# W1's first two tiles loaded by halves of the contraction, W0's chunks split in halves, 22 products of zeros at the start, and gap-free odd tokens

### What is the reference?

```python
# layer 0: one adapter per sequence (b), 8 sequences of 256 tokens
x1 = x  + x  @ W0.T + bias0 + 2 * (x @ A0[id]) @ B0[id]
# layer 1: 8 experts of rank 16, two chosen per token
logits = x1 @ Wr.T + 5 * one_hot(language_id)
gates  = softmax of the two largest logits, zero elsewhere
y = x1 + x1 @ W1.T + 2 * sum_e gates[e] * (x1 @ A1[e].T) @ B1[e].T
```

### What does the change do?

W1's tiles 0 and 1 held 128 rows each with the whole contraction; now tile u holds all 256 rows of the first stage with half of the contraction, chunks 0 to 3 (u = 0) or 4 to 7 (u = 1). So tile 1 is loaded after W0's chunk 2 instead of after chunk 0, and chunk 0 is multiplied by all 256 columns at once instead of twice by 128. Each chunk of W0, not the first alone, is copied and subtracted in two halves, with a signal for each, and VectorE subtracts a chunk right behind its addition. GpSimd clears `b0w` first of all, and TensorE multiplies 22 times these zeros (512 columns, bank 7) before the first stage. The odd tiles' tokens lie in rows 0 and 1 of `w1_hi`, 1,024 columns each without gaps.

```diff
         def w1_place(u):
-            return (0, 2)[u] if u < 2 else KT + u
+            return (0, 4)[u] if u < 2 else KT + u
         def w0_place(k):
-            return k + 2 if k else 1
+            return k + 1 if k < 3 else k + 2
...
         def w1_source(u):
+            if u < 2:
+                return turned(u)[:, :].rearrange("p (b k j) -> p b k j", b=2 * 4, k=KT // 2)
             if u == OT + 1:
                 return turned(u)[:, 0:KT * 32].rearrange("p (k j) -> p k j", k=KT)[:, :, 0:E]
             return by_chunk(turned(u)[:, :])
         def w1_target(w, u):
+            if u < 2:
+                return w[:, u * KT // 2:(u + 1) * KT // 2, 0:F].rearrange("p k (b j) -> p b k j", b=2 * 4)
...
-        def w0_halves(k):
-            return (slice(0, KT // 2), slice(KT // 2, KT)) if k == 0 else (slice(0, KT),)
+        W0_HALVES = (slice(0, KT // 2), slice(KT // 2, KT))
...
         BW_BANKS = (0, 1, 2)
+        WARM_UP, WARM_BANK = 22, 7
...
         def x_parts(s):
-            return (xT_hi[:, :, :], xT_lo[:, :, :]) if s == 0 else (w1_hi[:, :, 0:P], w1_hi[:, :, P:2 * P])
+            if s == 0:
+                return xT_hi[:, :, :], xT_lo[:, :, :]
+            return tuple(w1_hi[:, row, 0:D].rearrange("p (k n) -> p k n", k=KT) for row in range(2))
...
         def load_w1(queue, u, groups=ALL):
+            if u < 2:
+                for a in groups:
+                    first = D // 4 * a + D // 8 * u
+                    queue.dma_start(raw(w1_place(u))[32 * a:32 * a + 32, :].rearrange("j (b n) -> j b n", b=2 * 4),
+                                    w1[0:F, first:first + D // 8].rearrange("(b j) n -> j b n", j=32)
+                                    ).then_inc(raw_in[w1_place(u) % len(RAW)], 16)
+                return
...
             load_w1(sp, 0, NEAR)
             load_w0(sp, 0, NEAR)
-            load_w1(sp, 1, NEAR)
-            load_w0(sp, 1)
+            load_w0(sp, 1, NEAR)
             sp.dma_start(adapters[0:1, :], adapter_ids.rearrange("(a b) -> a b", a=1)).then_inc(ids_in, 16)
             for slot in range(2):
                 sp.sem_inc(out_stored[slot], 16)
-            for k in range(2, KT):
+            load_w0(sp, 2)
+            load_w1(sp, 1)
+            load_w0(sp, 3)
+            for k in range(4, KT):
                 raw_free(w0_place(k))
                 load_w0(sp, k)
...
+            nc.gpsimd.memset(b0w[:, :].bitcast(F32), 0.0).then_inc(b0w_cleared, 1)
+            pool.wait_ge(b0w_cleared, 1)
             link(nc.gpsimd.memset(ident[:, :], 0.0))
...
-            nc.gpsimd.memset(b0w[:, :].bitcast(F32), 0.0).then_inc(b0w_cleared, 1)
-            pool.wait_ge(b0w_cleared, 1)
             x_low(0, 0)
...
-            for u in range(2):
-                pe.wait_ge(w1_lo_done, u + 1)
+            pe.wait_ge(b0w_cleared, 1)
+            for _ in range(WARM_UP):
+                nc.tensor.matmul(ps[:, WARM_BANK, 0:BANK], b0w[:, 0:P], b0w[:, 0:BANK], start=True, stop=True)
+            for k in range(KT):
+                if k % (KT // 2) == 0:
+                    pe.wait_ge(w1_lo_done, 1 + k // (KT // 2))
                 for m in range(KT):
-                    if u == 0 and m % (KT // 2) == 0:
-                        pe.wait_ge(w0_lo_done, 1 + m // (KT // 2))
-                    three(ps[:, m // 2, m % 2 * F + u * P:m % 2 * F + (u + 1) * P], *w0_part(m, 0), w1_hi[:, 0, w1_columns(u)],
-                          w1_lo[:, 0, w1_columns(u)], first=(u == 0 and m % 2 == 0), last=(u == 0), shared=(u == 1 or m % 2 == 1))
-            for k in range(1, KT):
-                pe.wait_ge(w0_lo_done, k + 2)
-                for m in range(KT):
+                    if m % (KT // 2) == 0:
+                        pe.wait_ge(w0_lo_done, 2 * k + 1 + m // (KT // 2))
                     last = three(ps[:, m // 2, m % 2 * F:(m % 2 + 1) * F], *w0_part(m, k), w1_hi[:, k, 0:F], w1_lo[:, k, 0:F],
-                                 first=False, shared=True)
+                                 first=(k == 0 and m % 2 == 0), last=(k == KT - 1), shared=(m % 2 == 1))
                     if k == KT - 1 and m % 2 == 1:
                         last.then_inc(first_summed, 1)
...
             def w0_high(k):
                 act.wait_ge(w0_one, k + 1)
-                for ms in w0_halves(k):
+                for ms in W0_HALVES:
                     copy(w0_target(0, k)[:, ms], w0_source(k)[:, ms]).then_inc(w0_hi_done, 1)
...
             load_w1(act, 0, FAR)
             load_w0(act, 0, FAR)
-            load_w1(act, 1, FAR)
+            load_w0(act, 1, FAR)
             w1_high(0)
-            w0_high(0)
+            for k in range(3):
+                w0_high(k)
             w1_high(1)
-            for k in range(1, KT):
+            for k in range(3, KT):
                 w0_high(k)
             for u in range(2, W1_LOADS):
                 w1_high(u)
...
             def w0_low(k):
-                for h, ms in enumerate(w0_halves(k)):
-                    dve.wait_ge(w0_hi_done, k + 2 if k else h + 1)
+                for h, ms in enumerate(W0_HALVES):
+                    dve.wait_ge(w0_hi_done, 2 * k + h + 1)
                     nc.vector.tensor_tensor(out=w0_target(1, k)[:, ms], in0=w0_source(k)[:, ms],
                                             in1=w0_target(0, k)[:, ms].bitcast(F32), op=ALU.subtract).then_inc(w0_lo_done, 1)
...
             w0_add_one(0)
             w1_low(0)
             w0_low(0)
+            w0_add_one(1)
+            w0_low(1)
+            w0_add_one(2)
+            w0_low(2)
             w1_turn(1)
-            w0_add_one(1)
+            w0_add_one(3)
             w1_low(1)
-            for k in range(2, KT):
+            w0_low(3)
+            for k in range(4, KT):
                 w0_add_one(k)
-                w0_low(k - 1)
+                w0_low(k)
             w1_turn(2)
-            w0_low(KT - 1)
             for u in range(3, W1_LOADS):
                 w1_turn(u)
```

More of the change, by code:

```diff
@@ L248, in raw_free @@
                     if w0_place(k) == earlier:
-                        sp.wait_ge(w0_lo_done, k + 2)
+                        sp.wait_ge(w0_lo_done, 2 * k + 2)
             def slot_id(b):
@@ L704, in w1_add_one @@
                 group = slice(32 * (u // 2), 32 * (u // 2) + 32)
-                first = raw(w1_place(u))[group, P * (u % 2):P * (u % 2) + 32]
-                diagonal = bass.AP(tensor=first.tensor, offset=first.offset,
-                                   ap=[list(first.ap[0]), [D // 4 + 32, 4], [1, 32]])
+                start, row = (D // 2 * u, D // 8) if u < 2 else (P * (u % 2), D // 4)
+                first = raw(w1_place(u))[group, start:start + 32]
+                diagonal = bass.AP(tensor=first.tensor, offset=first.offset, ap=[list(first.ap[0]), [row + 32, 4], [1, 32]])
                 one = ident[group, group].rearrange("p (a n) -> p a n", a=1).to_broadcast([32, 4, 32])
```

### Where does the old version spend its time?

One profiled execution on the slowest core, in us unless ns is written; L12 is line 12 of the kernel. 1 busy time (PEld: TensorE's weight loads), 2 busy tenths in 40 slices (PEclk: granted clock), 3 DMA queues, 4 the chain that ended last, 5 costly groups with the idle time before them and its releaser, 6 DMA issues.

```text
span 381.5 us, 6029 instructions
## 1 busy us (share of the span) xinstructions
PE 367.5 (96%) x2120; PEld 338.2 (89%) x2120; DVE 154.1 (40%) x432; ACT 91.0 (24%) x200; POOL 51.0 (13%) x61
## 2 busy tenths in 40 slices
PE   0999999999999999999999999999999999999995
PEld 0999998899888898998988989989989989899894
DVE  3769969981001254222233333332341350351220
ACT  3444421131110341211312222132113122131121
POOL 2000000000020012220320320311212022032000
PEclk9999999999999999999999999999999999999999
DMA  7999450001041001023221321411511611421101
GB/s 219 238 226 221 88 127 0 0 20 37 2 162 49 3 8 54 26 63 108 67 86 73 99 85 56 117 62 50 146 55 31 170 57 31 134 93 31 55 39 71
DMA packets 30359, 31.05 MB, mean 81 GB/s; under 512 B 12006, under 2 KB 26378, under 8 KB 30346
## 3 DMA queue, kind: packets, MB, share of 16 engines
q1 hardware_dynamic: 29674, 30.10, 29.3%
q10 hardware_dynamic: 672, 0.79, 0.7%
HBM read 21.29 MB, written 9.58 MB: 81 GB/s over the span
## 4 chain that ended last, share of the span: by engine, by line
PE 96%; DMA 1%; DVE 1%; ACTq 0%; ACT 0%; issue 0%
PE ps L392 23%; PE ps L394 22%; PE ps L393 22%; PE ps L438 6%; PE ps L437 6%; PE ps L480 6%; PE ps L440 6%; DMA stage<-in_L_cond_W 1%; PE ps L472 1%; PE ps L435 1%; PE ps L467 1%; PE ps L458 0%; PE ps L471 0%; PE ps L462 0%; PE ps L537 0%; DVE w_lo L724 0%
## 5 line engine op out<-in xcount | busy, mean ns | idle before, releaser
L392 PE MATMUL ps<-w_hi,w0m 128*128 128x256 f32 (+3 forms) x216 | 73.1, 339 | 9.7 <-DVE w0m L737 9.7
L394 PE MATMUL ps<-w_hi,w0m 128*128 128x256 f32 (+3 forms) x216 | 72.6, 336 | 0.0
L393 PE MATMUL ps<-w_lo,w0m 128*128 128x256 f32 (+3 forms) x216 | 72.5, 336 | 0.0
L392 PEld LDWEIGHTS ps<-w_hi,w0m 128*128 128x128 f32 x216 | 43.6, 202 | 11.8 <-DVE w_lo L724 9.7
L364 POOL TENSOR_TENSOR xT_lo<-stage,xT_hi 128x512 fp32r<-128x512 f32 x16 | 20.7, 1296 | 200.0 <-ACT xT_hi L585 198.8
L393 PEld LDWEIGHTS ps<-w_lo,w0m 128*128 128x128 f32 x216 | 43.6, 202 | 2.2
L394 PEld LDWEIGHTS ps<-w_hi,w0m 128*128 128x128 f32 x216 | 43.6, 202 | 2.1
L773 DVE SCALAR_TENSOR_TENSOR h_nat<-ps,h_part 128x16 f32<-128x16 f32 x16 | 2.8, 175 | 72.5 <-ACT h_part L585 72.5
L585 ACT ACTIVATE w_hi<-stage 128x512 fp32r<-128x512 f32 (+2 forms) x26 | 19.1, 763 | 53.8 <-PE ps L472 34.0
L768 DVE STREAM_TRANSPOSE stage<-stage 128x1024 f32<-128x1024 f32 x16 | 19.9, 1242 | 26.4 <-DMA stage<-in_x 26.4
L364 POOL TENSOR_TENSOR w_hi<-stage,w_hi 128x512 fp32r<-128x512 f32 x16 | 20.6, 1288 | 67.2 <-ACT w_hi L585 66.0
(11 more groups left out here) (125 smaller groups left out, 756.3 us busy)
## 6 DMA issues: line engine op xcount, KB each, us to landing
stage<-in_x SPq DMA_DIRECT2D x64, 128.0 KB, 2.9
out_y<-stage SPq DMA_DIRECT2D x15, 512.0 KB, 2.7
stage<-in_L_cond_W SPq DMA_DIRECT2D x58, 128.0 KB, 7.0
b0w<-bw_scratch SPq DMA_DIRECT2D x32, 72.5 KB, 2.3
bw_scratch<-stage SPq DMA_DIRECT2D x2, 512.0 KB, 3.0
stage<-in_L_cond_W ACTq DMA_DIRECT2D x6, 128.0 KB, 4.8
stage<-in_L_cond_A SPq DMA_DIRECT2D x4, 128.0 KB, 6.9
stage<-in_L_cond_lora_Bs SPq DMA_DIRECT2D x8, 64.0 KB, 2.0
```

Of the source, the lines that this page charges most:

```text
L392: nc.tensor.matmul(out_, x_hi, w_hi, start=first, stop=False, skip_group_check=shared)
L393: nc.tensor.matmul(out_, x_hi, w_lo, start=False, stop=False, skip_group_check=shared)
L394: return nc.tensor.matmul(out_, x_lo, w_hi, start=False, stop=last, skip_group_check=shared)
```

### What were the times without the change?

| what | before |
|---|---|
| time, median of 3 runs | 384.23 us (382.88 to 384.24) |
| the profiled execution: its own time, its span | 383.34 us, 381.5 us |
| busy share of the span | TensorE 96%, its weight loads 89%, VectorE 40%, ScalarE 24%, GpSimd 13% |
| granted TensorE clock | 1.00 throughout |
| the chain that ended last, by engine | TensorE 96%, transfers 1%, VectorE 1% |
| TensorE's only wait in the first 100 us | 9.7 us, for the low part of W0's first half chunk |
| transfers | 31.05 MB at a mean of 81 GB/s; in the first 40 us 212 to 239 GB/s |

### Did it help?

Run time went down by 0.99%.

The changed kernel takes 379.77 us (median of 6 runs, 379.02 to 380.94), the kernel before, timed beside it, 383.85 us. The ratio is 0.9901, with a 95% interval of 0.988 to 0.9922: 4.1 us, or 1%, faster.

The account below looks back on a forecast made before the run. The prediction took TensorE's own products and VectorE's preparation of their operands to bound the first 52 us, with VectorE left as the limit. 384.2 - 4.0 (earlier 392-column products) - 0.5 (odd tokens) = 379.7 us, range 377.9 to 382.2 us.

Parts of the forecast that it names:

- VectorE as the bound: Start, before the 392-column products: VectorE's end of W1, put at 48.5 us, sets their start, 4.0 us earlier than 52.5 us.
- The first stage at the full pace: TensorE's first stage: 192 products at the later pace need about 22 us, ending about 32 us instead of about 41 us.
- The zeros: Before the first stage: products of zeros run in idle time and leave TensorE at the later pace, 0.114 us a product.
- The odd tokens without gaps: Token loop: gap-free odd tokens may close part of a 0.14 us difference between stretches, eight times, for 0.5 us.
- The alternation of a longer and a shorter tile: Steady token loop: stretches of 15.05 and 14.91 us alternate; the gap-free odd tokens may close part of the difference.
- The way to the other side: Start: late first loads, serial VectorE chunks costing 0.7 us each for seven, idle TensorE slowing: 385 us; slower given 0.04.

### Why was the prediction right?

The forecast was 379.7 us and the kernel took 379.77 us. That they agree to 0.1 us is in part luck: 4.5 us were forecast, counted from 384.2 us, and 4.1 us were won, from 383.85 us, at which the kernel before was timed beside it. The bound that the prediction named, VectorE's preparation of W1, was right; what it said of the zeros was not what made the gain.

The main cause of the gain is the width of chunk 0's products. Before, chunk 0 was multiplied by W1's first two tiles one after the other, in 48 products of 128 columns; the change makes 24 of 256. At the slow pace of the start a product of 128 columns takes 0.213 us, just as one of 256 does, so the 24 dropped ones are 24 x 0.213 = 5.1 us. And the narrow ones didn't bring TensorE to its full pace: before, 62 products ran at 0.213 us, until 23 us; with wide ones and no zeros only 24, until 14.8 us. So 14 more ran at 0.118 us, another 1.3 us, and the first stage ended at 34.7 instead of about 41.1 us. Two runs show that this is the cause. With chunk 0 put back to narrow products, and the new loads, split chunks and order of the engines kept, the kernel took 383.06 us, almost all of the gain gone; with wide products as the only change to the kernel before it took 380.68 us, although TensorE then had to start at 14.1 instead of 9.7 us. The loads by halves of the contraction let the wide products begin at 9.6 us; by the traces that is worth, with the split chunks and the new order of VectorE, 0.8 us more (first 392-column product at 49.80 without, 49.02 us with them, neither with zeros).

Point by point:

- VectorE as the bound: the prediction held that TensorE's part shrinks by far more than can be used, and that VectorE's end of W1, put at 48.5 us, sets the 392-column products. VectorE ended W1 at 48.26 us, and the products started at 48.94 us, 3.53 us earlier than before; 4.0 were forecast. The difference is TensorE's granted clock, which the prediction left out: TensorE waited 2.65 us for an earlier W1 subtraction of VectorE, came back at 0.50, and so reached these products 0.68 us after VectorE's end. With 11 products of zeros in that wait the clock stayed at 1.00 and the products started at 48.56 us, right behind VectorE's end at 48.51 us; in the run without any zeros they started at 49.02 us, right behind its end at 48.97 us. So VectorE's end is the bound where the low clock doesn't come first. That end lay between 48.26 and 48.97 us in these three kernels, although VectorE does the same work in them; why wasn't tried.
- The first stage at the full pace, from 9.7 to about 32 us plus short waits: it ran from 9.60 to 33.3 us, with a single wait of 0.56 us inside.
- The zeros, on which the prediction hung that pace: they do lift it, but the time doesn't need them, since the wide products reach the full pace by themselves. Without the zeros the kernel took 380.00 us against 379.77 us, intervals overlapping; the stage ended 1.4 us later, in time that TensorE would have spent waiting for VectorE. On the kernel before they brought 1.1 us alone, since the pace fell again among the narrow products at 12.4 us. This step was right in its result and wrong in what it gave the credit to.
- The odd tokens without gaps: forecast 0.5 us, measured 0.22 us. The chain of waits of the kernel before, then of the kernel after, in the token loop (start, length, what):

```profile
158.55 1.40 PE ps L480 x9
...
376.56 1.33 PE ps L480 x6
```

```profile
154.94 1.40 PE ps L494 x9
169.98 1.40 PE ps L494 x9
184.85 1.41 PE ps L494 x9
...
372.73 1.32 PE ps L494 x6
```

218.01 us become 217.79 us. The two kernels tried that keep the old places of the odd tokens need 218.01 and 218.00 us for this stretch, the three with the new ones 217.79 us each, so the 0.22 us belong to the new places. The alternation of a longer and a shorter tile, which the prediction hoped to close in part, stays: 15.04 and 14.87 us, where it was 15.05 and 14.91. What makes it wasn't tried.
- The way to the other side, late first loads and 0.7 us for each serial chunk: the 0.70 us are there in six of the eight chunks, but the first product came at 9.60 us, and VectorE's end moved by only 0.5 us: before, it had waited 0.77 to 0.79 us for the transfers of five chunks, and these waits are gone. Even the 0.5 us can't be put down to the serial chunks, because with wide products as the only change to the kernel before, and VectorE's old order, its end came at 48.26 us as well.

The sum, 3.53 us before the 392-column products, 0.22 us in the loop and 0.08 us between them, is the 3.8 us by which the span shrank; the medians differ by 4.1 us.

### What carries over to other kernels?

Look at the distance of the starts of products of different width before counting columns: where 128 columns cost what 256 do, halving the width doubles the number of products and the time, and a stage that can begin early with narrow products may lose to one that begins later with wide ones. Then find what the next engine allows, for that caps the gain: here the first stage ended at 33.3 instead of about 41.1 us (96 products of 0.118 us ahead of 52.47 us), and VectorE, with the low clock behind the wait for it, let 3.5 of these 7.8 us through. That low clock is a cost to look for wherever a stage gets faster and then waits longer: behind the 2.65 us wait it was 0.50. Products of zeros are worth trying only where the engine's pace, and not a wait behind it, sets the end.

### What did the runs show of the hardware?

- A product of 128 columns in this type costs the same as one of 256: 0.213 us at the slow pace, and 0.11 against 0.118 us at the full one. Each product has a weight load of its own of 128 x 128, about 0.33 us long at the slow pace and 0.19 us at the full one whatever the product's width; whether that load sets the cost of the narrow product wasn't tried.
- TensorE's pace at the start rose after 5.2 us of 256-column products in one run, after 3.7 us in another, and not in 10.3 us of 128-column ones. Raised by zeros, it fell after 2.5 us of 128-column products that ran back to back, behind a wait of 1.09 us, while 256-column ones behind a wait of 0.82 us kept it; whether the width or the wait made it fall wasn't tried. After a wait of 2.65 us the granted clock was 0.50; after one of 1.95 us, without the zeros, it stayed at 1.00 in the profiled execution, but two of the other three executions of that kernel have a mean clock of 0.995, as the changed kernel's has, so it may have fallen there. Where the clock is recorded, the two paces go with 0.50 and 1.00, its levels of 1.2 and 2.4 GHz. The Trainium skill, "TensorE: Matmul & The Clock Gate", Part 1, "What's actually happening", says that the half clock is the default and that activity releases it; the slow start of every run without zeros agrees, though 10.3 us of 128-column products did not release it.
- The granted clock of a window is only as good as its records: in the kernel before it reads 1.00 between 14 and 20 us, where products came 0.2 us apart, but the clock records of that trace begin only at 23.0 us, where the pace rises (at 14.7 us in the changed kernel without zeros, at 17.8 us with wide products alone). So the 1.00 "throughout" of the kernel before, and the one read beside the slow pace, are no reading of it. From the first record on, each fall and rise before the token loop lies where the pace changes. The Trainium skill, "TensorE: Matmul & The Clock Gate", Part 1, "Seeing it yourself", warns that the recorded clock events have been seen to be unreliable; here they were not wrong but missing at the start, and there the distance of the starts is the reading to go by.
